# Value projection ahead of the gate projection, and one selection pass moved to another group

## The edit

TensorE computes the value projection of the next group ahead of its gate projection, and ScalarE copies the value ahead of the gate's tanh. Of a coming tile the two halves of the 1024 hidden values change banks, and the second half alone waits until the gate is read out of bank 7. The selection passes are dealt 8, 8, 8 and 1 over the groups 2, 3, 0 and 1, where it was 7, 8, 8 and 2. In group 1 no pass stands behind the rotation any more; the one left comes behind the softmax minimum.

```diff
--- before.py
+++ after.py
@@ -56,10 +56,10 @@
 F_PARTS = ((P, 0, 0, 3 * P, 0), (P, 1, 0, 2 * P, 3), (LAST, 1, 2 * P, P, KI - 1))
 V_F = 2 * len(F_PARTS)
 
-TOP_OF = {2: (0, 7), 3: (7, 15), 0: (15, 23), 1: (23, N_TOP - 1)}
+TOP_OF = {2: (0, 8), 3: (8, 16), 0: (16, 24), 1: (24, N_TOP - 1)}
 TOP_FIRST = 8
 TOP0_AT = 27
-Z_BANKS = (7, 4)
+Z_BANKS = (4, 7)
 
 X_SCALE = 512.0
 OG_DOWN = 2.0 ** 17
@@ -516,10 +516,10 @@
                     ins = pe.transpose(bank[:, 5, k * P:(k + 1) * P], xn[:, k * P:(k + 1) * P], ident[:])
                 ins.then_inc(z_t, 1)
 
-            def l0_z(j):
+            def l0_z(j, *halves):
                 reached(pe, z_part, j, 1, 1)
                 reached(pe, z_c, j, 2, 2)
-                for c in range(2):
+                for c in halves:
                     n = 0
                     for s in range(2):
                         for k in range(KD):
@@ -614,7 +614,7 @@
             ins.then_inc(t_lr, 1)
             l0_xnT(0)
             table(4, 5, 6, 7, 8)
-            l0_z(0)
+            l0_z(0, 0, 1)
             table(9, 10)
             reached(pe, z_sb, 0, 2, 2)
             y_back(0, 1, 2, 3)
@@ -634,7 +634,7 @@
             table(*range(2 * LUT + 7, LUT + TOP0_AT))
             pe.wait_ge(z_c, 4)
             l0_hT(0)
-            l0_z(1)
+            l0_z(1, 0, 1)
             table(LUT + TOP0_AT)
             l0_out(0)
             table(*range(LUT + TOP0_AT + 1, 3 * LUT))
@@ -814,27 +814,30 @@
                 if nxt:
 
                     if g == -1:
-                        pe.wait_ge(g_lo, 4)
+                        pe.wait_ge(g_lo, 3)
                         reached(pe, z_sb, 1, 2, 2)
-                    if prv:
-                        unit(pe, c_o, i, g - 1, 1, 5)
-                    project(bank[:, 7, :], 3, n1).then_inc(p_g, 1)
-                    if g == 0 and tile2:
-                        unit(pe, v_s2, i, g - 1)
-                        l0_xnT(i + 2)
                     if now:
                         unit(pe, v_soft, i, g, 1, N_SOFT)
                         unit(pe, v_su, i, g)
                     project(bank[:, 4, :], 2, n1).then_inc(p_v, 1)
+                    if g == 0 and tile2:
+                        unit(pe, v_s2, i, g - 1)
+                        l0_xnT(i + 2)
+                    if g == -1:
+                        pe.wait_ge(g_lo, 4)
+                    if prv:
+                        unit(pe, c_o, i, g - 1, 1, 5)
+                    project(bank[:, 7, :], 3, n1).then_inc(p_g, 1)
                 if g == 1:
                     if tile1:
                         unit(pe, c_o, i, g - 1, 1, 5)
                         unit(pe, v_s2, i, g - 1)
                         l0_hT(i + 1)
                     if tile2:
+                        unit(pe, c_v, i, g + 1)
+                        l0_z(i + 2, 0)
                         unit(pe, v_sg, i, g + 1)
-                        unit(pe, c_v, i, g + 1)
-                        l0_z(i + 2)
+                        l0_z(i + 2, 1)
                     if tile1:
                         unit(pe, v_sc, i, g + 1)
                         l0_out(i + 1)
@@ -1085,14 +1088,14 @@
 
                     unit(act, v_sc, i, g + 1)
                     act.activation(es[:, (g + 1) % 2, :], es[:, (g + 1) % 2, :], ACT.Exp, scale=exp_scale).then_inc(c_es, 1)
+                    unit(act, p_v, i, g + 1)
+                    unit(act, p_s2, i, g - 1)
+                    act.activation(v_sb[:, (g + 1) % 2, :], bank[:, 4, :], ACT.Copy, scale=unscale).then_inc(c_v, 1)
+                    if g == 0 and tile2:
+                        l0_xnT(i + 2)
                     unit(act, p_g, i, g + 1)
                     unit(act, g_osg, i, g - 1)
                     act.activation(sg[:, (g + 1) % 2, :], bank[:, 7, :], ACT.Tanh, scale=half_unscale).then_inc(c_th, 1)
-                    if g == 0 and tile2:
-                        l0_xnT(i + 2)
-                    unit(act, p_v, i, g + 1)
-                    unit(act, p_s2, i, g - 1)
-                    act.activation(v_sb[:, (g + 1) % 2, :], bank[:, 4, :], ACT.Copy, scale=unscale).then_inc(c_v, 1)
                 if g == 1 and tile1:
                     l0_hT(i + 1)
 
@@ -1497,7 +1500,8 @@
 
                 if nxt and g not in (0, 3):
                     next_rope()
-                    some(1)
+                    if g != 1:
+                        some(1)
                 if g == 0:
                     some(1)
                 if now:
```

## What the kernel has to compute

```python
# first layer, second branch
z = x_flat @ ternary_quant(W_syn).T + b_syn
k = max(1, int(N * (1.0 - TARGET_SPARSITY)))        # 102 of 1024
topv, _ = jax.lax.top_k(z, k)
thresh = topv[:, -1:]
hidden = jnp.where(z >= thresh, jax.nn.relu(z), 0.0)
out = hidden @ ternary_quant(W_out).T + b_out
...
# second layer, attention
v = (hs @ Wv.T).reshape(B, T, H, DV).transpose(0, 2, 1, 3)
...
ok = enz * jnp.einsum('bhtj,bhjm->bhtm', A, es)
qv = jax.nn.softmax(ok, axis=-1)
W2 = jnp.einsum('bhtm,bhjm->bhtj', qv * enz, es)
W2 = jnp.where(mask, W2, 0.0)
o = jnp.einsum('bhtj,bhjd->bhtd', W2, v)
g = (hs @ Wg.T).reshape(B, T, H, DV)
o_n = o * jax.lax.rsqrt(jnp.mean(o * o, axis=-1, keepdims=True) + EPS) * g_norm_weight
o_g = o_n * (g * jax.nn.sigmoid(g))
return o_g.reshape(B, T, H * DV) @ Wo.T
```

## Where the time went without the edit

| | |
|---|---|
| median of 3 runs | 1457.54 us (1456.94 to 1458.29) |
| the profiled execution | 1454.53 us, span 1452.7 us |
| TensorE matmuls busy | 1352.7 us (93%) |
| VectorE busy | 1261.0 us (87%) |
| ScalarE busy | 651.3 us (45%) |
| GpSimd busy | 731.2 us (50%) |
| 8-wide maximum over 1024 columns (L1135) | 208 times, mean 1221 ns |
| replacement over 1024 columns (L1132) | 192 times, mean 1209 ns |
| float16 matmuls of L510, projections among them | 1536 times, 9.9 us of idle time ahead of them |

### Profiler output for the unedited kernel

The page is one execution under the profiler, slowest core; times in us unless marked ns, Lnnn a source line. Parts: engine busy times, 40 slices in busy tenths (PEclk is TensorE's granted clock), DMA queues, the critical chain, the costliest instruction groups (busy, mean ns, idle before and its releaser), DMA issues.

```text
span 1452.7 us, 30399 instructions
## 1 busy us (share of the span) xinstructions
PE 1352.7 (93%) x10380; PEld 984.5 (68%) x10380; DVE 1261.0 (87%) x1906; ACT 651.3 (45%) x1916; POOL 731.2 (50%) x840
## 2 busy tenths in 40 slices
PE   5776479999999999999999999999999999999996
PEld 3333257777777777777777777777777777777775
DVE  7799798989898989999898999898999989896441
ACT  4365634444444444444444444444444444444352
POOL 3003835564645556465556464554646555646454
PEclk9899699999999999999999999999999999999998
DMA  9150000000000000000000000000000000000000
GB/s 318 68 180 27 7 1 9 1 12 1 11 0 4 7 4 7 4 7 0 11 0 11 0 11 0 4 7 4 7 4 7 0 11 0 7 1 5 2 5 4
DMA packets 20915, 27.87 MB, mean 19 GB/s; under 512 B 2854, under 2 KB 18906, under 8 KB 19852
## 3 DMA queue, kind: packets, MB, share of 16 engines
q1 hardware_dynamic: 20876, 27.36, 5.7%
HBM read 23.16 MB, written 4.19 MB: 19 GB/s over the span
## 4 chain that ended last, share of the span: by engine, by line
DVE 37%; PE 34%; issue 16%; ACT 5%; POOL 4%; DVEq 2%; DMA 0%; POOLq 0%; ACTq 0%; SPq 0%
PE bank L510 29%; DVE zbuf L1132 9%; DVE top L1135 6%; DVE arena L1426 4%; DVE arena L1465 2%; ACT arena L860 2%; DVE arena L1425 1%; PE bank L664 1%; POOL arena L1709 1%; ACT arena L1076 1%; DVE arena L1460 1%; DVE norm L1164 1%; DVE s_qk L1506 1%; DVE arena L1509 1%; DVE arena L1486 1%
## 5 line engine op out<-in xcount | busy, mean ns | idle before, releaser
L510 PE MATMUL bank<-arena 128*128 128x128 f32 (+3 forms) x3072 | 396.1, 284 | 7.1 <-ACT arena L860 4.9
L860 ACT ACTIVATE arena<-bank 128x512 f32<-128x512 f32 (+3 forms) x400 | 229.1, 612 | 379.5 <-PE bank L769 302.5
L510 PE MATMUL bank<-w_f,x_f 128*128 128x512 f16 x1536 | 361.9, 385 | 9.9 <-ACT arena L860 9.6
L510 PEld LDWEIGHTS bank<-arena 128*128 128x128 f32 (+2 forms) x3072 | 327.7, 182 | 49.7 <-issue 20.9
L510 PEld LDWEIGHTS bank<-w_f,x_f 128*128 128x128 f16 x1536 | 144.1, 99 | 178.6 <-ACT arena L860 16.8
L1135 DVE MAX8 top<-zbuf 128x8 f32<-128x1024 f32 x208 | 254.0, 1221 | 10.0 <-DVE zbuf L1132 2.8
L1132 DVE MATCH_REPLACE8 zbuf<-top,zbuf 128x1024 f32<-128x1024 f32 x192 | 232.1, 1209 | 0.2
L1697 POOL TENSOR_TENSOR arena<-arena 128x512 f32<-128x512 f32 x64 | 81.5, 1273 | 247.7 <-DVE arena L1426 247.1
L1679 POOL TENSOR_SCALAR small<-small 128x4 f32<-128x4 f32 x64 | 12.3, 193 | 261.5 <-ACT arena L1050 261.5
L1465 DVE RECIPROCAL arena<-csum 128x256 f32<-128x256 f32 x64 | 111.3, 1739 | 0.0
L1076 ACT ACTIVATE arena<-arena,small 128x64 f32<-128x64 f32 x256 | 85.5, 336 | 41.2 <-DVE small L1511 41.2
(11 more groups left out here) (237 smaller groups left out, 2417.2 us busy)
## 6 DMA issues: line engine op xcount, KB each, us to landing
wo<-in_u SPq DMA_DIRECT2D x4, 512.0 KB, 5.3
x_in<-in_u SPq DMA_DIRECT2D x16, 128.0 KB, 2.0
w_f<-in_wqT SPq DMA_DIRECT2D x2, 1024.0 KB, 6.1
w_f<-in_wvT SPq DMA_DIRECT2D x2, 1024.0 KB, 10.1
xy_scratch<-wo SPq DMA_DIRECT2D x4, 512.0 KB, 10.7
wo<-in_woT SPq DMA_DIRECT2D x1, 2048.0 KB, 8.3
xy_in<-xy_scratch SPq DMA_DIRECT2D x16, 128.0 KB, 2.0
result<-x_in SPq DMA_DIRECT2D x16, 128.0 KB, 1.7
```

What stands on the lines that cost most here:

```text
L510: return pe.matmul(o, lhsT, rhs, start=start, stop=stop)
L860: return act.activation(o, i_, ACT.Copy, scale=scale)
```

## Expected

The prediction took TensorE to bound the loop. A gain of 0.35 to 0.65 us a tile, 5 to 9 us over 14 tiles, plus 1 to 2 us from irregular tiles, took about 8 us off 1457.5: 1449.5 us, range 1443.0 to 1457.0.

## Measured

The kernel needs nearly the same time, 0.46% more.

The changed kernel took 1463.49 us (1460.46 to 1465.03, 6 runs) beside 1457.35 us for the kernel before on the same chip (1454.19 to 1458.29, 6 runs): ratio 1.0046, 95% interval 1.0035 to 1.0057. It is slower by almost half a per cent. The forecast was 1449.5 us, faster.

A forecast was written before the change was run, and what follows sets the result against it.

The forecast's parts named there:

- TensorE bounds the loop: Whole loop: TensorE's matmuls fill all but 0.70 us of a 79 us stretch, VectorE is busy 73.1 us of it.
- its two named waits: TensorE's waits in a tile, 0.35 us and 0.30 us, both on ScalarE's copies; removing them was to win 0.65 us.
- the second of them: Start of fourth group: 0.30 us wait for key and query copies; value copy first saves ScalarE about 0.69 us, enough for it.
- the first wait: Second group: gate projection waits 0.35 us for the attention output's copy; value projection first, and earlier exponentials, remove it.
- The wait for the mask: Fourth group: moved pass lengthens VectorE's third group 1.2 to 1.3 us, mask ends near 876.3, TensorE waits some 0.3 us.
- the forecast's 0.65 us: Fourth group: the scores that need the mask, starting near 876.7 us, would come 0.65 us sooner.
- The sum: Per tile: 0.65 us won less 0.3 us at worst, so 0.35 to 0.65 us; over 14 tiles 5 to 9 us.
- The 1 to 2 us from irregular tiles: Irregular tiles: a further gain of 1 to 2 us beside the 14 tiles' 5 to 9 us.
- The path to the other side: Longer third group makes VectorE late for later edge, mask, rotation, clip; TensorE waits 1.0 us a tile, not 0.65; 1462 us.
- The chance of 0.09 for slower: Whole kernel: slower 0.09, beside faster 0.76 and within 0.2% 0.15.
- VectorE's own waits absorb most of the rest: After the moved pass: beyond TensorE's some 0.3 us at the mask, VectorE's waits take up most of its added length.

## Review

### Why the prediction was wrong

**The main cause.** One selection pass of VectorE went from the second group of four heads, where VectorE had spare time, to the third, which ends in the score mask that TensorE needs; the mask had 1.1 us to spare, the pass costs 1.45 us, and the new order brings TensorE there 0.25 us sooner. With everything else of the change kept and that pass dealt back, the kernel took 1452.91 us in place of 1463.49 us and was faster than before (ratio 0.9985 in place of 1.0046); with the passes moved and the old order of the projections kept, it took 1462.01 us (1.0041). The new order of the projections alone took 1451.13 us (0.9966, interval 0.9954 to 0.9979). So the change holds a gain and a larger loss.

The difference between starts of the same TensorE instructions shows where a tile's time went. The four stretches make up the parts of a tile that changed; all others agree within 0.01 us:

| stretch of TensorE's program (us) | before | order alone | passes alone | both | both, pass dealt back |
|---|---|---|---|---|---|
| second group, transposes of the gated output to those of the hidden values | 7.27 | 7.19 | 7.36 | 7.37 | 7.37 |
| from there to the query and key transposes of the third group | 4.46 | 4.37 | 4.37 | 4.37 | 4.38 |
| third group, gated output's transposes to those of the coming tile's normalised rows, in the fourth group | 12.97 | 12.72 | 12.97 | 12.72 | 12.72 |
| from there to the fourth group's transposes of the gated output (mask and scores between) | 6.80 | 6.79 | 7.16 | 7.42 | 6.79 |
| whole tile | 78.39 | 77.99 | 78.78 | 78.79 | 78.15 |

**That TensorE bounds the loop, and that its two named waits would go: right.** The gate projection waited 0.35 us for the copy of the attention output, and the fourth group's score matmuls waited 0.30 us for query and key copies. Neither wait is in the changed kernel's ordinary tiles; the idle time ahead of the float16 matmuls fell from 9.9 to 0.6 us in all. The third row of the table, 0.25 us less, is the second of them, and it comes from the order: with the passes alone it stays at 12.97 us.

**That moving the pass away helps the first wait: right, but worth nothing.** The value projection does not need the copied output, so once it comes first nobody waits for earlier exponentials. The order alone has no such wait, with the pass in its old place. The forecast counted the pass among the helpers and didn't ask what the order would do without it.

**What comes behind the gate projection: the step left out.** The forecast took away 0.35 us in the second group and put nothing in its place. But TensorE next transposes the hidden values, and VectorE can't mask those sooner: its work stands behind a state update that waits for TensorE's state matmuls, and those didn't move. The projections come 0.4 us earlier against them and the masking doesn't, so the transposes wait 0.17 us with the order alone and 0.35 us in the changed kernel. The gate wait's whole gain is given back: the first two rows of the table make 11.73 us before and 11.74 us after. Masked inside VectorE's own 1.75 us gap instead, with the rest of the change kept, the hidden values are there in time and a tile takes 78.24 us in place of 78.79 us, and the kernel 1455.01 us (ratio 0.9996). That shows the cost, 0.55 us a tile, which is nearly as much as the moved pass's.

The second half of this wait is GpSimd's. The moved pass lets the exponentials end sooner, so GpSimd's long product (128x512) is over sooner and its two short ones (128x256) fall upon VectorE's masking, which takes 1.81 us where it took 1.63 us. The kernel before, in an ordinary tile:

```profile
1003.01 1.27 POOL L1709 TENSOR_TENSOR arena<-arena 128x512 f32<-128x512 f32 x1 [1.67 <-ACT arena L860]
...
1003.73 1.63 DVE L1143 SCALAR_TENSOR_TENSOR zbuf<-zbuf,thr 128x1024 f32<-128x1024 f32 x1
...
1004.24 1.71 POOL L1714 TENSOR_TENSOR arena<-arena 128x256 f32<-128x256 f32 x1
```

In the changed kernel the masking starts together with the first short product. The same is seen when the pass isn't moved to the third group: the kernel with the pass dealt back but placed behind the softmax minimum has the same 1.81 us, and its tile is 0.16 us longer than that of the order alone. In the changed kernel GpSimd's first short product runs from 1010.17 to 1010.89 us, the masking ends at 1011.97 us, and the second product, 0.61 us long where it is alone, takes 1.47 us and ends 0.47 us behind the masking. The Trainium skill, page "SBUF — State Buffer", section "SBUF: two separate sides", says that a VectorE instruction with two SBUF inputs and a GpSimd instruction that reads SBUF hold a common pair of ports exclusively, and whichever comes second is blocked for the whole of the other. The traces agree on the block: masked early, where only the tail of a GpSimd product stood in its way, the same instruction took 1.28 us, and in every tile of all eight kernels it ends 1.08 to 1.18 us behind the end of the GpSimd instruction that it met at its start, however long it took itself (1.28 to 2.31 us). Which of the two comes first isn't to be read from the starts in the profile: at 1010.16 us VectorE's row begins 0.01 us ahead of GpSimd's at 1010.17 us, and still it is VectorE that waits.

**The wait for the mask: right in place, mis-sized, and not bounded.** The forecast had about 0.3 us, from a pass of 1.2 to 1.3 us and scores that start at 876.7 us. Measured from the third group's rotation (the first product of it) to the end of the mask, the changed kernel takes 16.63 us (1023.42 to 1040.05) and the kernel before 15.18 us (860.19 to 875.37 in the irregular tile that the forecast was read from; 15.17 us in an ordinary one): the pass costs 1.45 us, its value load and its gaps with it. The start of the scores was read from the wrong row. The pair of score matmuls at 876.76 us reads the state; the pair ahead of it reads the masked scores, and it starts at 876.49 us. In the changed kernel it is this pair that waits (1040.10 us). So the mask had 1.1 us to spare (876.49 less 875.37), and a pass of 1.45 us takes that and 0.33 us more. TensorE waits 0.55 us, and the stretch is 0.62 us longer (7.42 against 6.80). The 0.25 us won just ahead of it are part of this: with the passes alone the stretch is longer by 0.36 us, with the order too by 0.62 us. TensorE arrives sooner at an edge that VectorE sets. It is 0.25 us and not the forecast's 0.65 us by which it arrives sooner, as VectorE's third group begins with a wait for TensorE (0.51 us in both kernels) and so moves along with whatever is won ahead of it. So four terms were off: the pass by 0.2 us, the row of the scores by 0.2 to 0.3 us, the new end of the mask by 0.3 us (875.37 and a pass of 1.2 to 1.3 us make 876.6 us, and the forecast had 876.3), and the other way TensorE's arrival by 0.4 us. With the measured ones the wait comes to 0.58 us (1.45 less 1.12 and 0.25 more); the 0.3 us came out only half as large because the last error hid part of the others.

**The sum.** The forecast had 0.65 us won less 0.3 us at worst, so a tile 0.35 to 0.65 us shorter. Measured by the rows of the table: 0.09 and 0.25 us won, 0.10 and 0.62 us lost, a tile 0.38 us longer in sum and 0.40 us by its own period. The 1 to 2 us from irregular tiles did come: two of the 14 periods are shorter than before, by 0.37 us (80.97 to 80.60) and 0.94 us (77.55 to 76.61). The path to the other side was named (VectorE late for every later edge, TensorE waiting 1.0 us a tile in place of 0.65 us, 1462 us) and happened in part: the changed kernel's TensorE waits 0.90 us a tile, but only the 0.55 us at the mask come from VectorE's longer third group. The 0.35 us at the hidden values stand in the second group and weren't named. That 1462 us lies near the measured 1463.49 us is in part luck, as the loop lost 3.4 us and the rest lies outside it. The chance of 0.09 for slower was too small. The forecast leant on "VectorE's own waits absorb most of the rest", which was read from its share of busy time and not from its waits between the moved pass and the edge. Between the third group's rotation and the mask it waits for no other engine at all; from there to the next tile's second group it does so twice, 0.33 and 0.29 us, less than half a pass. Dealing the pass to the fourth group in place of the third bears that out: the mask is in time, two other waits of 0.22 and 0.35 us appear, and the kernel takes 1466.06 us.

**What stays open.** The kernels with the moved pass lose some 2 to 3 us more than their tiles explain: the changed one has 3.4 us in the loop and 6.1 us in the median. One pass more stands in the start, and the gate's later tanh delays the clearing of two state buffers in the step ahead of the first tile; with the clearing put ahead of VectorE's read of the gate, TensorE's 2.7 us wait for it vanished, the next wait grew from 2.0 to 4.3 us, and the time stayed (1462.16 us). How the rest divides between the start and the runs' scatter wasn't settled.

### What to carry to other kernels

When work moves from one place of a fully used engine to another, add up that engine's own waits between the new place and the next edge that another engine needs, and the time that this edge has to spare. A busy share of 93% over a tile says nothing of either. Here there was no wait and 1.1 us to spare for a pass of 1.45 us, and the waits behind that edge came to 0.62 us more. When a wait on the critical engine is removed, follow that engine to its next semaphore and ask whether its producer moves along: if the producer is released by something that stays, most of the gain only changes its name. And where one change does two things that aim at the same wait, cost each alone: here one was enough, and the other was pure loss.

### What the runs showed of the hardware

The same VectorE instruction over two SBUF inputs of 128x1024 float32 took 1.28, 1.63 or 1.81 us, by which GpSimd product stood beside it, and each time it ended 1.08 to 1.10 us behind the end of that product. A GpSimd product of 128x256 took 0.61 us alone and 1.47 us behind it. The wait lies inside the length of the row and not in the idle time ahead of it, so a view of waits doesn't show it. A GpSimd product that came half a microsecond sooner, and that TensorE didn't stand waiting for, made a tile about 0.16 us longer.
